# A fused attention, gated mixing and expert kernel: one expert dispatch of 23 slot tiles against two dispatches of 13 and 17

### What is the reference?

```python
x = x + cross_attention(layernorm(x), ctx, ctx)        # 16 heads of 8, 257 keys
u = layernorm(x)
xf = concat([u[:, :1], u[:, 1:] @ WB.T]); xb = concat([u[:, 1:] @ WBf.T, u[:, -1:]])
gamma = sigmoid(xf @ w1.T + xb @ w2.T + b)
x = x + gamma * (xf + xb) + (1 - gamma) * u
h = layernorm(x)
weights, experts = top_k(h @ gate_kernel, 2); weights = softmax(weights)     # 8 experts
x = x + sum over the 2 chosen e of weight_e * ((silu(h @ w0[e]) * (h @ w1[e])) @ wo[e])   # hidden width 512
```

### What does the change do?

The token tiles are cut into two parts: tiles 0 to 2 (at most 13 slot tiles) and tiles 3 to 7 (at most 17), 30 slot tiles in all. Token tiles 0 to 4 walk through the chain one at a time inside the attention loop, a step at a fixed number of passes behind their attention; the slots of part 0 are computed in the loop too. After the loop the slot tiles of part 0 run, and the chain of tiles 5 to 7 and the slot computation of part 1 are put between slot tiles 0 to 10, one piece behind each. The mixing is rewritten (the shifted features go straight into the product, two products per tile, and a third for the first and last token of a sequence), and the sigmoid is computed as a tanh. The expert's two first matrices are no longer kept in SBUF and copied by ACT and DVE: each slot tile loads its 512 KB from memory, in three buffers. The products that only kept PE busy in the chain are gone. The diff, cut:

```diff
+WALK = 5
+PARTS = ((0, 3), (3, NT))
+PART_TILES = tuple(hi - lo for lo, hi in PARTS)
+PART_ROWS = tuple(TOPK * 128 * n for n in PART_TILES)
...
+MOST_TILES, MOST_SLOTS = max(PART_TILES), max(PART_SLOTS)
...
+NO_ROW = TOPK * TOK
...
...
+            steps = {}
+            for i in range(WALK):
+                for name, behind in (("wo", 8), ("turn1", 10), ("mix", 11), ("turn2", 14), ("logits", 15)):
+                    if b == BPT * i + behind:
+                        steps[name] = i
+            return steps
+        MIX_VECTORS_AT, RANKS_AT, SLOT_ROWS_AT = 9, 25, 28
...
+            def load_w01(s):
+                if s in PART_FROM:
+                    sp.wait_ge(tile_expert_ready, PART_FROM.index(s) + 1)
+                expert = sp.value_load(tile_expert[0:1, s:s + 1], min_val=0, max_val=E - 1)
+                if s >= W01_BUFS:
+                    sp.wait_ge(up_half_done, s - W01_BUFS + 1)
+                sp.dma_start(w01_now[s % W01_BUFS][:], w01[bass.ds(expert, 1), :, :, :].rearrange("e p m f -> p (e m) f")
+                             ).then_inc(w01_in[s % W01_BUFS], 16)
...
+            for s in range(SLOT_TILES):
+                if s == 11:
+                    store_rows(1)
+                load_w01(s)
+                if s == 20:
+                    first_results()
+                if s == 25:
+                    store_first()
...
+            def normalise1(i):
+                pool.wait_ge(var1_ready, i + 1)
+                own(pool.tensor_tensor(rstd[:, i:i + 1], var_eps[:, i:i + 1], minus_half[:, i:i + 1], ALU.pow))
+                pool.tensor_scalar(norm_tok[:, i, :], x1_tok[:, i, :], mean_var[:, i, 0:1], rstd[:, i:i + 1],
+                                   ALU.subtract, ALU.mult).then_inc(norm1_ready, 1)
...
+            def normalise2(i):
+                pool.wait_ge(x2_var_ready, i + 1)
+                own(pool.tensor_tensor(rstd[:, i:i + 1], var_eps[:, i:i + 1], minus_half[:, i:i + 1], ALU.pow))
+                pool.tensor_scalar(rows_tok[:, i, 0, 0:D], x2_tok[:, i, :], mean_var[:, i, 0:1], rstd[:, i:i + 1],
+                                   ALU.subtract, ALU.mult).then_inc(x3_ready, 1)
...
+                for i in range(WALK):
+                    if b == BPT * i + 10:
+                        normalise1(i)
+                    if b == BPT * i + 11:
+                        keep_sum(i)
+                    if b == BPT * i + 14:
+                        normalise2(i)
+                    if b == BPT * i + 15:
+                        twin(i, i + 1, i + 1)
+                if b == RANKS_AT + 1:
+                    row_weights(0)
+                if b == SLOT_ROWS_AT:
+                    rows_in_tiles(0)
+                if b == B - 1:
+                    gather(0)
+                    gather(1)
+            last_row = [pool.to_reg(rows - 1) for rows in PART_ROWS]
...
+            def end_part(s):
+                if s == 0:
+                    pool.wait_ge(var1_ready, WALK + 1)
+                    pool.tensor_tensor(rstd[:, late], var_eps[:, late], minus_half[:, late], ALU.pow).then_inc(rstd_ready, 1)
+                elif s == 2:
+                    pool.wait_ge(norm1_ready, WALK + 1)
...
-                if s + SLOT_BUFS < SLOT_TILES:
-                    pool.wait_ge(slot_turned, s + 1)
-                    pool.wait_ge(meta_kept, s + 1)
-                    gather(s + SLOT_BUFS)
-            for n in range(2):
-                t = half_tiles(n)
-                for c in range(TOPK):
-                    pool.wait_ge(plane_in[TOPK * n + c], 16)
+            for s in range(SLOT_TILES):
...
+            def gates(t, nth):
+                act.wait_ge(gate_log_ready, nth)
+                act.wait_ge(mix_ready, 3)
+                act.activation(gate_tanh[:, t], gate_in_log[:, t], ACT.Tanh, scale=0.5, bias=half_b[:]
+                               ).then_inc(gate_ready, 1)
...
+                for i in range(WALK):
+                    if b == BPT * i + 12:
+                        act.wait_ge(o_masked_ready, b - 1)
+                        act.wait_ge(mix_ready, 1)
+                        act.activation(z_tile(i, 0).rearrange("p (k q) -> p k q", q=SQ)[:, :, 1:SQ],
+                                       o_bank[:, 384:512].rearrange("p (k q) -> p k q", q=SQ)[:, :, 1:SQ],
+                                       ACT.Copy).then_inc(z_ready, 1)
+                    if b == BPT * i + 13:
+                        gates(slice(i, i + 1), i + 1)
...
-            def gate_weights(s):
-                expert = act.value_load(tile_expert[0:1, s:s + 1], min_val=0, max_val=E - 1)
-                if s >= 2:
-                    act.wait_ge(gate_half_done, s - 1)
-                act.activation(w01_now[s % 2][:, 0, :], w01_sb[:, bass.ds(expert, 1), 0, :].rearrange("p e f -> p (e f)"),
-                               ACT.Copy).then_inc(gate_w_ready, 1)
...
+            def mix_products(i, dst):
+                for m in range(2):
+                    pe.matmul(dst[:, 0:D + 1], z_tile(i, m), mix_sb[:, m, :], start=(m == 0), stop=(m == 1))
+                return pe.matmul(dst[:, D + 1:D + 3], edge_tile(i).rearrange("p k q -> p (k q)"), vec_sb[:, V_W12],
+                                 start=True, stop=True)
...
+            def walk_products(b):
+                steps = walks(b)
+                if "mix" in steps:
+                    pe.wait_ge(z_ready, steps["mix"] + 1)
+                    pe.wait_ge(edge_ready, steps["mix"] + 1)
+                    mix_products(steps["mix"], o_bank[:, 128:128 + D + 3])
+                if "logits" in steps:
+                    i = steps["logits"]
+                    pe.wait_ge(x3_ft_ready, i + 1)
+                    pe.wait_ge(gate_in, 16)
+                    pe.matmul(o_bank[:, 264:264 + E], norm_ft[:, tile(i)], gate_sb[:], start=True, stop=True)
+                if "turn2" in steps:
+                    i = steps["turn2"]
+                    pe.wait_ge(x3_ready, i + 1)
+                    pe.transpose(o_bank[:, 256:384], rows_tok[:, i, 0, 0:D], ident[:])
+                if "wo" in steps:
+                    i = steps["wo"]
+                    pe.wait_ge(att_ready, i + 1)
+                    pe.matmul(o_bank[:, 384:512], att_ft[:, tile(i)], w_sb[:, W_O], start=True, stop=True)
+                if "turn1" in steps:
+                    i = steps["turn1"]
+                    pe.wait_ge(norm1_ready, i + 1)
+                    pe.transpose(o_bank[:, 384:512], norm_tok[:, i, :], ident[:])
+                if b == MIX_VECTORS_AT:
+                    pe.wait_ge(mix_in, 16 * 2)
+                    for m in range(2):
+                        pe.matmul(o_bank[:, 128 + 2 * m:130 + 2 * m], mix_back_sb[:, m, :], vec_sb[:, V_W12],
+                                  start=True, stop=True)
+                if b == RANKS_AT:
+                    ranks(0, o_bank[:, 384:512])
+                if b == SLOT_ROWS_AT:
+                    slot_rows(0, o_bank[:, 384:512])
             def weigh_values(b):
...
+            def end_part(s):
+                late = range(WALK, NT)
+                if s == 0:
+                    pe.wait_ge(x1_kept, WALK + 1)
+                    output_product(NT - 1, NT)
+                elif s == 2:
+                    pe.wait_ge(norm1_ready, WALK + 1)
+                    for t in late:
+                        last = pe.transpose(bank[7][:, tile(t - WALK)], norm_tok[:, t, :], ident[:])
+                    last.then_inc(turned1, 1)
+                elif s == 3:
+                    pe.wait_ge(z_ready, WALK + 1)
+                    pe.wait_ge(edge_ready, WALK + 1)
+                    for t in late:
+                        last = mix_products(t, bank[6][:, (D + 3) * (t - WALK):(D + 3) * (t - WALK + 1)])
+                    last.then_inc(mixed_done, 1)
+                elif s == 6:
+                    pe.wait_ge(x3_ready, WALK + 1)
+                    for t in late:
+                        last = pe.transpose(bank[7][:, tile(t - WALK)], rows_tok[:, t, 0, 0:D], ident[:])
+                    last.then_inc(turned2, 1)
+                elif s == 7:
+                    pe.wait_ge(x3_ft_ready, WALK + 1)
+                    for t in late:
+                        last = pe.matmul(bank[7][:, 384 + E * (t - WALK):384 + E * (t - WALK + 1)], norm_ft[:, tile(t)],
+                                         gate_sb[:], start=True, stop=True)
+                    last.then_inc(logits_done, 1)
+                elif s == 8:
+                    ranks(1, bank[6]).then_inc(ranks_done, 1)
+                elif s == 10:
+                    slot_rows(1, bank[6]).then_inc(slot_row_done, 1)
+                elif s == PART_SLOTS[0] + 1:
+                    pe.wait_ge(slot_row_ready, 2)
+                    pe.wait_ge(slot_ft_ready, PART_SLOTS[0])
+                    for bk, lo, hi in ((4, LATE_LO, LATE_MID), (6, LATE_MID, LATE_HI)):
```

(161 more changed lines are left out.)

651 lines of the change are left out of this document (318 added, 333 removed).

### What does the profiler show before the change?

One profiled execution on the slowest core, in us unless ns is written; L12 is line 12 of the kernel. 1 busy time (PEld: TensorE's weight loads), 2 busy tenths in 40 slices (PEclk: granted clock), 3 DMA queues, 4 the chain that ended last, 5 costly groups with the idle time before them and its releaser, 6 DMA issues.

```text
span 250.5 us, 6373 instructions
## 1 busy us (share of the span) xinstructions
PE 217.0 (87%) x2091; PEld 176.5 (70%) x2091; DVE 154.4 (62%) x515; ACT 138.1 (55%) x420; POOL 120.1 (48%) x256
## 2 busy tenths in 40 slices
PE   7789999999999999998679971688989898899970
PEld 6667777777777777776436750278878798789970
DVE  2588878686877777777374768524545344445812
ACT  2388878889898979898324222134443444434300
POOL 2744563637374544425535131355556556555303
PEclk9999999999999999999999995699999999999996
DMA  6695141231509200000000007021111111121052
GB/s 195 227 347 176 62 151 61 71 141 24 190 5 313 65 3 1 4 4 0 3 0 1 3 0 171 11 53 28 28 33 44 33 34 44 39 37 34 12 168 86
DMA packets 12609, 18.17 MB, mean 73 GB/s; under 512 B 1823, under 2 KB 8227, under 8 KB 12578
## 3 DMA queue, kind: packets, MB, share of 16 engines
q1 hardware_dynamic: 10738, 14.64, 18.5%
q0 software_dynamic: 1408, 2.58, 4.7%
q10 hardware_dynamic: 432, 0.54, 0.7%
HBM read 14.07 MB, written 4.01 MB: 72 GB/s over the span
## 4 chain that ended last, share of the span: by engine, by line
PE 71%; DVE 11%; DMA 6%; issue 4%; another core or an unknown queue 2%; POOL 2%; ACT 1%; POOLq 1%; DVEq 0%; SPq 0%; ACTq 0%
PE bank L903 15%; PE bank L751 11%; PE bank L741 9%; PE bank L723 8%; PE bank L913 7%; PE bank L781 7%; PE bank L725 6%; DMA pt_sb<-planes 2%; PE bank L758 2%; DMA vec_sb<-vectors 1%; DVE stats L967 1%; PE bank L832 1%; DVE at_slot L1199 1%; DMA slot_sb<-table,slot_row 1%
## 5 line engine op out<-in xcount | busy, mean ns | idle before, releaser
L601 ACT ACTIVATE p_sb<-bank,neg_max 128x257 f32<-128x257 f32 x128 | 59.0, 474 | 17.4 <-DVE neg_max L1042 17.4
L903 PE MATMUL bank<-slot_ft,w_now 128*128 128x128 f32 x368 | 48.1, 277 | 6.1 <-issue 5.7
L1042 DVE TENSOR_REDUCE neg_max<-bank 128x1 f32<-128x257 f32 x128 | 46.6, 418 | 6.4 <-PE bank L741 6.0
L903 PEld LDWEIGHTS bank<-slot_ft,w_now 128*128 128x128 f32 x368 | 44.6, 192 | 7.9 <-issue 7.3
L610 ACT ACTIVATE pt_sb<-bank 128x512 f32<-128x512 f32 x64 | 35.0, 611 | 0.3 <-PE bank L751 0.3
L535 POOL DMA_INDIRECT planes<-y_sb,y_row x21 | 21.2, 1011 | 26.7 <-DVE slot_meta L1218 18.8
L751 PE MATMUL bank<-ident,p_sb 128*128 128x128 f32 x256 | 33.3, 273 | 0.8 <-ACT pt_sb L610 0.8
L455 POOL TENSOR_TENSOR o_half<-o_masked 128x64 f32<-128x64 f32 x32 | 10.2, 318 | 46.6 <-DVE o_masked L1071 46.6
L1264 DVE TENSOR_TENSOR hid_ft<-silu_sb,bank 128x512 f32<-128x512 f32 x23 | 15.8, 687 | 26.4 <-remote 9.7
L652 ACT ACTIVATE slot_ft<-bank 128x128 f32<-128x128 f32 x23 | 6.4, 277 | 43.3 <-PE bank L892 41.3
L751 PEld LDWEIGHTS bank<-ident,p_sb 128*128 128x128 f32 x256 | 28.9, 141 | 1.4 <-ACT p_sb L601 1.0
(11 more groups left out here) (178 smaller groups left out, 315.1 us busy)
## 6 DMA issues: line engine op xcount, KB each, us to landing
w_sb<-w SPq DMA_DIRECT2D x8, 512.0 KB, 5.0
ctx_sb<-ctx_keys SPq DMA_DIRECT2D x7, 512.0 KB, 4.2
wo_sb<-wo SPq DMA_DIRECT2D x8, 256.0 KB, 5.2
table<-rows_tok SPq DMA_DIRECT2D x2, 520.0 KB
planes<-zero_rows SPq DMA_DIRECT2D x2, 512.0 KB, 6.8
pt_sb<-planes SPq DMA_DIRECT2D x4, 256.0 KB, 5.3
out<-norm_tok SPq DMA_DIRECT2D x2, 256.0 KB, 2.3
x_tok<-x SPq DMA_DIRECT2D x1, 448.0 KB, 4.9
```

Source lines behind the costliest of these rows:

```text
L601: act.activation(p_sb[b % 2][:, g, :], s_bank[g][:, 0:SKV], ACT.Exp, bias=neg_max[b % 2][:, g:g + 1], accum_out=sum_last[:, 0, b, g:g + 1] ...
L903: last = pe.matmul(bank[2 * m + s % 2][:, tile(c)], w01_now[s % 2][:, m, tile(c)], slot_ft[s % 2][:], start=True, stop=True)
L1042: dve.tensor_reduce(neg_max[b % 2][:, g:g + 1], s_bank[g][:, 0:SKV], AX.X, ALU.max, negate=True).then_inc(max_ready, 1)
```

### What were the times without the change?

| What | us |
|---|---|
| median of three runs (lowest to highest) | 250.8 (249.96 to 254.4) |
| profiled execution, its own time | 252.36 |
| span of the profiled execution | 250.5 |
| PE busy | 217.0 (87%) |
| PE weight loads busy | 176.5 (70%) |
| DVE busy | 154.4 (62%) |
| ACT busy | 138.1 (55%) |
| POOL busy | 120.1 (48%) |

### Did it help?

The kernel now needs 10.7% more time.

The changed kernel took 277.95 us (median of ten runs, 276.09 to 280.44), the kernel before 251.08 us beside it. The ratio is 1.1071, with a 95% interval of 1.1021 to 1.112: 27 us slower, where 7 us faster was forecast. Ratios and intervals here go by unprofiled executions in the faster of two states alone, those of the kernel before from the same job beside them, so a ratio need not be the quotient of two medians.

A forecast was written before the change was run, and what follows sets the result against it. PE was taken to bind the loop, followed by a 37.4 us serial chain, slot tiles and tail. 250.8 - 35 (chain) + 13 (slot tiles) + 8 (chain's rest, boundary) + 8 (loop), about 1 off the tail: 244 us, range 234 to 257.

The forecast's parts named there:

- The serial chain: Between attention loop and slot tiles: 37.4 us with little for PE; off the path, 35 us saved.
- seven more slot tiles: Slot tiles: 30 tiles cost about 87 us instead of 74, plus 13.
- the chain's rest: Between slot tiles: the late chain still needs PE, estimated at 5 us.
- the boundary between the two parts: Between the parts' slot tiles: a fresh table and four gathers in a row, some 3 us of waiting.
- the walk of five token tiles through the chain inside the loop: Attention loop: added PE and DVE work, with DVE close to full and delaying the maxima, plus 8 us.
- the loads "arrive in time": Slot tiles: 512 KB weight loads, asked for more than two periods ahead, assumed in time for 2.9 us a tile.
- The strongest way to the other side: Slot tiles and loop: late loads from shared DMA, 3.4 us a tile, loop +12, about 263 us; slower by over 2%: 0.21.
- The price of a slot tile: Slot tiles: 2.9 us each without weight copies on ACT and DVE, near the undisturbed 2.79.
- The growth of the loop: Attention loop: longer by 8 us in all, as DVE's bursts delay the maxima.
- DVE's added work in the loop: Attention loop: perhaps 17 us more on DVE in all, which has a quarter of its time free.

### Why was the prediction wrong?

**What it said.** The serial chain between the attention loop and the slot tiles takes 37.4 us; without it 35 us are saved; seven more slot tiles cost 13, the chain's rest and the boundary between the two parts 8, the walk of five token tiles through the chain inside the loop 8; about 244 us. The kernel took 277.95 us against 251.08, ratio 1.1071.

**The main cause.** Two costs in the slot tiles, each isolated by a run, are together larger than what the removed chain gives back. The weight loads of two slot tiles were issued late because SyncE's queue was held up: with the store of the first part's result moved behind the loads, and the second table's store moved to another engine's queue, the kernel took 262.04 us (ratio 1.0324), 15.9 us less. And the seven more slot tiles that two paddings need cost 23.4 us: the kernel before with 30 slot tiles took 275.37 us against 251.93. Against them stand 18.2 us by which the first slot tile starts earlier. Without the held-up queue the change would still be 3% slower.

**The step that failed worst: the loads "arrive in time".** The prediction made the slot tiles cost +13 + 8 = +21 us; between the products that turn the first and the last slot tile the traces show +45.2 (70.5 to 115.8 us). It looked at how early the buffers come free, two periods ahead, and not at what stands in the same queue in front of the load. SyncE ran its program in order: a store that had to wait for POOL's sum held the load of slot tile 26 from 236.1, when its buffer was free, to 247.66 us, and PE stood 7.9 us. The second table's store held the load of slot tile 11 from 178.2 to 183.94 us, and PE stood 2.4 us. With only these stores moved the stretch was 16.3 us shorter, 99.5 us. Of that, 13.7 us lie at these two slot tiles: 10.3 us are the waits themselves, and the other 3.4 us come behind them, where eight products took 2.0 instead of 1.06 us at a low clock. The last 2.5 us lie in the first three slot tiles, which ran at a clock of 0.99 with the stores moved and had run at 0.53; no run shows that the stores have to do with that.

**The strongest way to the other side was named for the wrong reason.** It was that the weight loads would come late because the DMA engines are shared with gathers and scatters: 3.4 us a slot tile and 12 us for the loop, 263 us. With the stores moved, the same 30 loads beside the same gathers and scatters leave PE idle ahead of its first products for 0.4 us in all, and the DMA engines are busy 0.63 of the time from 146 to 246 us. Bandwidth was not the limit; the order of issue was. That this kernel's 262.04 us lie next to those 263 is chance: its slot tiles took 3.15 us and its loop grew by 18.

**The price of a slot tile was sized too low.** The 2.9 us for each of 30 tiles took 2.79 us as the undisturbed period, with little added because ACT and DVE no longer copy weights. But 2.79 us is the shortest of the steady periods, and in every kernel here longer ones stand between them. With the stores moved the slot tiles alternate between 2.79 and 3.65 us, as PE also waits for DVE to scale results by the slots' weights (3.6 us in six waits, 0.6 at most); the mean of slot tiles 17 to 29 is 3.15 us. The last twelve periods of the kernel before have a mean of 3.32 us, so a slot tile became cheaper by some 0.2 us and not by 0.3 from a mean of 3.20; that the missing copies are the reason was not tested by themselves. Over 29 periods the difference between 3.15 and 2.9 is 7 us. What is left of the 99.5 us beside 29 periods of 3.15, 8 us, is what the prediction put down for the chain's rest and the boundary. The seven more tiles cost 3.35 us each in the kernel before.

**The growth of the loop was sized too low.** The prediction left 35 - 8 = 27 us ahead of the slot tiles; the traces show 18.2. The 35 are right: from the last pass of the loop (where DVE takes up its keys and values) to the first slot tile it is 12.8 instead of 48.2 us, 35.4 less. But this last pass comes 17.2 us later than before (131.72 against 114.56), and not 8. The lag grows by 2.1 to 2.7 us in each four passes from pass 12 on, to 6.7 us by pass 23, and then by 10.5 us in eight passes, where the choice and the placing of slots stand. Two runs on the kernel with the stores moved bear on it. Leaving out two of the five walked tiles brought the first slot tile 6.6 us forward. Cutting up the placing and moving it away from POOL's large product brought the last pass 4.7 us forward, in a profiled execution that was 2.4% above the kernel's quickest. Neither brought the end clearly forward (ratios 1.0292 and 1.0365 against 1.0324). Every kernel with the placing cut up also had POOL's first two gathers moved behind the loop, and PE then waited 3.3 to 3.4 us for the first of them, so the gain of the order was never measured without this loss. So both amount and order stretch the loop, but how its 17 us divide between them isn't settled. Of the 6.6 us with three walked tiles, 2.5 were lost again in the first three slot tiles, at a clock of 0.68 in their first 9.6 us against 0.99.

**What was right.** The chain did leave the path and gave its 35 us. The boundary between the parts costs what was put down for it (a wait of 3.4 us, then 3.8 us with the stores moved, against 3). DVE's added work in the loop, put at 17 us, is 18.6 (103.69 us busy up to the last pass against 85.07); what it costs was misjudged, not its size.

### What carries over to other kernels?

When loads are put in a queue that also issues stores, write down for each load what waits stand in front of it in program order, not only when its buffer comes free: two stores in front of loads cost 15.9 us here. Splitting a padded dispatch multiplies the padding, and every empty tile costs a full one; weigh that against the serial stretch first, as 23.4 us of padding took most of a 37.4 us chain. Take the mean period of a pipeline and not its shortest one as the price of a step. And work put in the gaps of a loop that is 96% busy on its first engine isn't free even where another engine has a quarter of its time free: up to the last pass PE was busy for 11.7 us more (122.30 against 110.57) and DVE for 18.6, and the loop grew by 17 us.

### What did the hardware show that was not expected?

A wait of PE costs more than its length. Behind waits of 2.40, 3.37 and 7.88 us the eight 128x128 products took 1.9 to 2.05 us, against 1.06 us at full clock.

DVE stood while POOL ran one large product, though only at some operations. In the changed kernel the 16-bit sum over 24 elements that ends the choice of experts took 1.78 us beside the product of 128x1024 by which POOL spreads scales:

```profile
108.81 1.95 POOL L593 TENSOR_TENSOR scale_rows<-scales,query_ident 128x1024 f32<-128x1024 f32 x1
109.02 1.78 DVE L1297 TENSOR_TENSOR chosen<-pick 128x24 bf16<-128x24 f32 x1
```

The same line over 40 elements took 0.20 us later in the same execution, where POOL had no such product. With the choice one pass later it took 0.18 us:

```profile
111.52 0.18 DVE L1303 TENSOR_TENSOR chosen<-pick 128x24 bf16<-128x24 f32 x1
```

The Trainium skill's page "SBUF — State Buffer", under "Who interferes with whom", says that a DVE instruction with two inputs in SBUF contends with a POOL instruction that reads SBUF, that tensor_scalar operations, as the comparisons here are, can as well in their two-port mode, and that whoever comes second fully blocks. The traces agree: the sum reads two SBUF tensors and ended at 110.80, 0.04 us behind POOL's product. With the placing cut up, three 16-bit comparisons took 2.48 us beside such a product of 1.92 us, against 0.70 us for three beside two short ones of 0.32 and 0.25 us. Of the first three it was the one that started 0.02 us behind the large product that took 1.95 us. One row fits less well: a POOL product of 128x1 elements ran from 111.24 to 111.82, and the sum at 111.52 was not held up by it.
